# One pool of seven PSUM banks, and a plan with an order per engine, for a five-layer cross-attention kernel

## The chip, the cores and the metric

The kernel runs on one Trainium2 chip, on all 8 cores, with two batches of the 16 on each core. The cores don't talk to each other. The metric is the device time in microseconds (us) of the slowest core. On each core TensorE (PE), VectorE (DVE), ScalarE (ACT), GpSimd (POOL) and SyncE (SP) run their own instruction streams in order and are tied together by semaphores alone.

## The reference

Each batch has x (256 x 128) and a context (1601 x 128). Four parts follow each other, each with post- or pre-norm and residuals; attention has 16 heads of 8 dimensions:

```python
def _mha(q_in, kv_in, ...):
    Q, K, V = heads(q_in @ wq + bq), heads(kv_in @ wk + bk), heads(kv_in @ wv + bv)
    probs = softmax(Q @ K.T / sqrt(8))
    return (probs @ V) @ wo + bo
x = ln(x + mha(x, x));  x = ln(x + mha(x, ctx));  x = ln(x + ff(x))              # L0
x = x + causal_mha(ln(x), ln(x));  x = x + mha(ln(x), ctx);  x = x + ff(ln(x))   # L1
x = ln(x + masked_mha(x, ctx))                                                   # L2
x = ln(x + linear_attention(elu(x), elu(ctx), ctx))                              # L3
```

## The kernel before, in words

*Jobs.* A job (p, b) is attention layer p of batch b. Layers 0 and 2 are self-attention (2 is causal) with 256 keys, layers 1, 3 and 4 are cross-attention with 1601 keys (4 is masked, and the linear attention follows it). Ten jobs on a core. Heads come in pairs (one in each 64-row half of the array) and in quads of four heads.

*What a job does.* `qproj`, `kproj`, `vproj` make Q, K and V; Q and K are cut into three bf16 parts (`qsplit`, `ksplit`). `qr` and `kr` put the parts into head rows by a matmul with a 0/1 matrix, copied out by ScalarE (L1267) and VectorE (L1417); for cross jobs the keys go through DRAM instead (`kstore`, `kspread` on POOL's DMA queue). The softmax subtracts the true row maximum, so the scores are computed twice. First with the queries on the partitions: `mx` (two 512-column matmuls at L1098, one per head of a pair, into two banks), each bank reduced by VectorE (L1389 for cross, L1392 for self); `mxt` does the last 65 keys. `nm` splits the negative maxima of a quad into bf16 parts on POOL (L1614 to L1621), `mt` transposes them (L1126), and ScalarE copies them as extra rows of the queries (L1231). Then with the keys on the partitions: `st` (four matmuls at L1017 into two banks), one exponential of 128 x 1024 by ScalarE (L1212) into one of 6 SBUF slots, and `pv` (L1035) adds the products with V up in the bank `out_bank`; `qc` copies this to SBUF. When the four quads are done, `tsu0`, `tsu1`, `tat`, `op`, the norms `ln`, `nl`, the feed-forward `f0`, `f1`, `ff` and `tX`, `tT` carry x to the next layer.

*PSUM.* There are 8 banks. `out_bank` takes one. Two score tensors of two banks each alternate: step n waits until the exponential of step n-2 is done (L1005 to L1007). All other products share a ring of three banks (`WORK_BANKS`, class `Ring`, L620): each fill takes the next bank in turn, in the order of the plan, and waits until the fill three earlier was read out. `mx` and `mxt` are two fills, the other products one. The reader frees a bank by a semaphore: a reduction carries it itself, a copy is followed by a wait for its end and a `sem_inc` (L1234, L1247, L1270, L1294 and so on; such a line in the trace, as "ACTq L1270", is the release of a bank).

*What sets the order.* `make_plan` (L342) is a list scheduler that runs when the program is built. `stages(t)` (L157) gives for each task the engines that it passes and a duration on each, as `("pe", 0.26), ("dve", 1.3)` for `mx`. In each round it lists the tasks that are ready, finds the soonest, and of those at most `NEARLY` = 0.32 us later takes the one with the lowest `urgency` (L271: `mx` 1.5, `st` 5, `pv` 5, each less a lead for self-attention and for batch 0). It then books all stages of that task, on all its engines, at once:

```python
for n, (e, dur) in enumerate(stages(t)):
    if e != "dma":
        time = max(time, free[e])
        ...
        free[e] = time + dur
```

So there is one list, `PLAN`, and every engine walks it in the same order (`for task in PLAN`: L912, L976, L1193, L1359, L1557), doing its part of each task. Maxima run at most two quads ahead for each kind of attention (`more_maxima`), scores follow quad by quad (`more_scores`).

Of the kernel before, what the change touches and what calls it, by code (L numbers as in the profile page):

```python
# [28 lines left out]
B = B_ALL // CORES  # L29
# [41 lines left out]
WORK_BANKS = 3  # L71
# [85 lines left out]
def stages(t):  # L157
# [15 lines left out]
    if name == "load_ctxn":  # L173
        return [("sp", 1.3), ("bus", 5.5), ("dma", DMA_LATENCY)]
# [22 lines left out]
    if name == "nm":  # L197
        return [("dve", 0.25 if cross else 0.02), ("pool", 1.4)]
# [14 lines left out]
    if name[:2] == "ln":  # L213
        return [("dve", 1.0), ("pool", 1.0)]
# [22 lines left out]
    if name == "amask":  # L237
# [5 lines left out]
URGENCY = {"mt": 1,  "nm": 0.5, "qc": 1.5, "mx": 1.5, "mxt": 1, "st": 5,  # L243
           "pv": 5, "kv": 1.5, "phik1": 1.5, "phik2": 5, "phik3": 5, "kproj": 5, "vproj": 4}

SELF_LEAD = 2
# [5 lines left out]
LATER1 = 0  # L252

KEYS_FIRST = -4
# [11 lines left out]
MX_BACK = 1  # L266

# [73 lines left out]

def make_plan():  # L342
    plan, done, waiting = [], {}, {}
    free = {e: 0.0 for e in ("pe", "act", "dve", "pool", "sp", "bus")}
# [3 lines left out]
    ring = [0.0] * WORK_BANKS  # L348
# [5 lines left out]
    def prepare_keys(j, first):  # L354
# [35 lines left out]
    for j in jobs:  # L390
# [4 lines left out]
        for quad in range(NQUAD):  # L395
            made = [add("qr", j, quad, after=made)]
# [37 lines left out]
    def ready_time(t):  # L434

        after = list(waiting[t]) if t in waiting else []
        time = 0.0
        name, j = t[0], t[1]
        for n in range(len(work_fills(t))):

            time = max(time, ring[n] - n * BANK_APART)
        for x in after:
            if x not in done:
                return None
            time = max(time, done[x] + HOP)
# [4 lines left out]
        engine = stages(t)[0][0]  # L450
        return max(time, free["pe"]) if engine == "pe" else time
# [59 lines left out]
    while waiting:  # L511
# [6 lines left out]
        for t in waiting:  # L518
# [21 lines left out]
            options.append((time, rank, t))  # L540
        soonest = min(o[0] for o in options)
        time, _, t = min((o for o in options if o[0] <= soonest + NEARLY), key=lambda o: (o[1], o[0]))
        del waiting[t]
        plan.append(t)
        if t[0] in ("mx", "mxt"):
            max_queue[kind(t[1])].pop(0)
        if t[0] == "st":
            exp_queue.pop(0)
            exps.append(t)
        for n, (e, dur) in enumerate(stages(t)):  # L550
            if e != "dma":
                time = max(time, free[e])
                if n == 0 and len(work_fills(t)) == 2:
                    dur += max(0.0, ring[1] - time)
                free[e] = time + dur
            time += dur
            done[t] = time
            time += HOP
        for x in takes(t):
            held.add(x)  # L560
        for x in gives(t):
            held.discard(x)
            given[x] = done[t] + HOP
        fills = len(work_fills(t))
        for n in range(fills):
            ring.pop(0)
            ring.append(done[t] + HOP - (fills - 1 - n) * stages(t)[1][1] / 2)
    return plan


PLAN = make_plan()


def tasks(*names):
    return [t for t in PLAN if t[0] in names]
# [44 lines left out]
class Ring:  # L620


    def __init__(self, ready, free):
        self.ready, self.free = ready, free
        self.index = {f: n for n, f in enumerate(f for t in PLAN for f in work_fills(t))}

    def bank(self, fill):
        return self.index[fill] % WORK_BANKS

    def wait_free(self, eng, fill):  # L630
        n = self.index[fill]
        if n >= WORK_BANKS:
            eng.wait_ge(self.free[n % WORK_BANKS], n // WORK_BANKS)

    def wait_ready(self, eng, fill):
        n = self.index[fill]
        eng.wait_ge(self.ready[n % WORK_BANKS], n // WORK_BANKS + 1)

    def wait_used(self, eng, fill):

        n = self.index[fill]
        eng.wait_ge(self.free[n % WORK_BANKS], n // WORK_BANKS + 1)


def build(nc, t, out):
    with ExitStack() as ctx:
# [118 lines left out]
        k_ready = {k: Signal(sem(f"k_ready{k}"), [a[1:] + (x,) for a in tasks("kproj") if kind(a[1]) == k  # L765
                                                  for x in range(1 if masked(a[1]) else 2)]) for k in KEYS}
        v_ready = Signal(sem("v_ready"), [a[1:] for a in tasks("vproj")])
# [3 lines left out]
        q_rows = Signal(sem("q_rows"), [a[1:] for a in tasks("qr")])  # L771
        k_rows = Signal(sem("k_rows"), [a[1:] for a in tasks("kr")])
# [3 lines left out]
        quads = [a[1:] for a in tasks("nm")]  # L776
        max_ready = Signal(sem("max_ready"), [q for q in quads if kind(q[0]) == CROSS])
        max_split = Signal(sem("max_split"), [q + (n,) for q in quads for n in range(4)])
        max_placed = Signal(sem("max_placed"), [a[1:] + (n,) for a in tasks("mt") for n in range(2)])
# [9 lines left out]
        post_v = Signal(sem("post_v"), [(a[1], x) for a in PLAN for x in vector_steps(a)])  # L789
        post_g = Signal(sem("post_g"), [(a[1], x) for a in tasks("lnA", "lnB", "lnC") for x in (a[0] + ".v", a[0] + ".r")])  # L790
        phi_begun = Signal(sem("phi_begun"), [a[1] for a in tasks("phik1")])
        post_a = Signal(sem("post_a"), [(a[1], x) for a in PLAN for x in scalar_steps(a)])
        out_stored = sem("out_stored")
        ring = Ring([sem(f"work_ready{w}") for w in range(WORK_BANKS)], [sem(f"work_free{w}") for w in range(WORK_BANKS)])
# [112 lines left out]
        def _(sp):  # L907
# [4 lines left out]
            for task in PLAN:  # L912
# [22 lines left out]
                elif name == "load_ctx" and j != FIRST_CROSS:  # L935
                    prev = prev_in([a[1] for a in tasks("load_ctx")], j)

                    wait_apart(sp, v_ready.sem, v_ready.at((prev, len(VCHUNK[CROSS]) - 1)))
# [32 lines left out]
        def _(pe):  # L971
# [4 lines left out]
            for task in PLAN:  # L976
# [21 lines left out]
                full = [ring.ready[ring.bank(f)] for f in fills]  # L998
                if name == "st":
# [5 lines left out]
                    if n >= 2:  # L1005

                        pe.wait_ge(probs_ready.sem, probs_ready.at(all_steps[n - 2]))  # L1007

                    if j.p == CAUSAL:
                        for a in range(2):  # L1010
                            nc.tensor.matmul(score[n % 2][:, a, :, :], ident_bf[:], causal_k[:], start=True, stop=False)
                    rows = ALL_ROWS if masked(j) else MASK_ROW
                    for x, (tl, pr) in enumerate([(TAIL, pair), (TAIL, pair + 1)] if s == "tail" else [(tl, pair) for tl in step_tiles(s)]):
                        m = tile_rows(tl) if k == CROSS else 128
                        for a in range(2):
                            half = slice(HALF * a, HALF * a + rows)
                            last = nc.tensor.matmul(score[n % 2][0:m, a, x, :], kx[k, j.b][half, pr, 128 * tl:128 * tl + m], qx[j.b][half, pr, :],  # L1017
                                                    start=j.p != CAUSAL, stop=j.p != CAUSAL or x == 1, tile_position=(HALF * a, 0))
                    last.then_inc(scores_ready.sem, 1)
                elif name == "pv":  # L1020
                    quad, s = task[2], task[3]
                    if quad == 0 and s == 0:
                        pe.wait_ge(v_ready.sem, v_ready.at((j, len(VCHUNK[k]) - 1)))
# [162 lines left out]
        def _(act):  # L1186
# [6 lines left out]
            for task in PLAN:  # L1193
# [9 lines left out]
                if name == "st":  # L1203
# [8 lines left out]
                    nc.scalar.activation(probs[0:m, n % PROB_SLOTS, :, :, :], score[n % 2][0:m], ACT.Exp).then_inc(probs_ready.sem, 1)  # L1212
# [497 lines left out]
```

## Time and profile before

| | |
|---|---|
| median of 3 runs | 729.87 us (729.5 to 733.99) |
| profiled execution | 728.88 us |
| its span, slowest core (core 1) | 727.0 us |
| spans of the eight cores | 719.2 to 727.0 us |
| TensorE, VectorE, ScalarE, POOL busy | 87%, 72%, 66%, 23% of the span |
| DMA moved | 44.02 MB |

All rows below are of core 1 in that one execution. In rows of instructions the columns are start, length, engine, line, operation, output <- input, and in brackets the idle time of that engine just before, with what ended it. PE is a matmul, PEld the load of its stationary operand; both are TensorE. An fp32 matmul appears as two entries.

### The profile page before, as it was taken

Reading aid. Unit: us, or ns where it says so; the run is one execution under the profiler, and the core shown is the slowest. Engines: PE = TensorE matmul, PEld = TensorE weight load, DVE = VectorE, ACT = ScalarE, POOL = GpSimd, SP = SyncE. Lnnn points to the kernel's source line nnn. Section 1 sums busy time; section 2 is a strip of 40 time slices with the busy share of each in tenths; the row PEclk is TensorE's granted clock in tenths of the full one; section 3 lists DMA queues with packets and bytes.
Section 4 is the critical chain, followed back from the end, with each engine's and each line's share of the span. In section 5 each row is a group of like instructions: output and inputs, shape, how many; then the busy total and the mean of one; then the engine's idle time right before and its main releaser. Section 6 shows DMA issues by size and latency. Waiting matters only on the chain.

```text
span 727.0 us, 15940 instructions; the slowest of 8 cores (719.2 to 727.0 us)
## 1 busy us (share of the span) xinstructions
PE 634.1 (87%) x6316; PEld 290.5 (40%) x6316; DVE 525.9 (72%) x1006; ACT 478.2 (66%) x639; POOL 166.3 (23%) x343
## 2 busy tenths in 40 slices
PE   5788868989999999899898899989999999979981
PEld 3443523333354433344443344533344345423321
DVE  5585478996867667498759688668986777998704
ACT  3467614748887668668584767686885866847770
POOL 3524310605203410010110361236120220010001
PEclk9999967988999999799999999998999999987985
DMA  4228978001391200047000102851164110000000
GB/s 107 87 91 134 190 217 116 1 2 45 103 129 46 114 25 1 1 65 119 1 2 1 47 29 109 116 121 69 69 90 58 46 47 1 2 1 8 2 1 7
DMA packets 12564, 44.02 MB, mean 61 GB/s; under 512 B 1206, under 2 KB 6328, under 8 KB 12362
## 3 DMA queue, kind: packets, MB, share of 16 engines
q0 software_dynamic: 5440, 29.84, 20.9%
q1 hardware_dynamic: 6764, 12.23, 6.2%
q8 instruction: 50, 0.82, 0.5%
q10 hardware_dynamic: 288, 0.95, 0.4%
q14 instruction: 22, 0.18, 0.1%
HBM read 27.67 MB, written 15.04 MB: 59 GB/s over the span
## 4 chain that ended last, share of the span: by engine, by line
PE 54%; DVE 25%; ACT 10%; issue 5%; DMA 4%; POOL 1%; ACTq 0%; POOLq 0%; DVEq 0%; SPq 0%
DVE part_max L1389 18%; PE out_bank L1035 16%; PE work L1098 10%; PE score L1017 7%; PE work L1057 5%; ACT probs L1212 4%; DMA ctx_n<-in_ctxT_dram 3%; ACT qx L1231 3%; PE work L1078 2%; PE work L1073 2%; PE work L1112 1%; PE work L1133 1%; PE work L1126 1%; PE work L1167 1%; PE work L1174 1%
## 5 line engine op out<-in xcount | busy, mean ns | idle before, releaser
L1389 DVE TENSOR_REDUCE part_max<-work 128x1 f32<-128x512 f32 x576 | 363.6, 683 | 86.0 <-PE work L1098 80.2
L1212 ACT ACTIVATE probs<-score 128x1024 f32<-128x1024 f32 (+1 forms) x344 | 335.9, 1023 | 86.4 <-PE score L1017 76.4
L1098 PE MATMUL work<-kx,qx 51*128 51x512 bf16 (+4 forms) x896 | 196.5, 347 | 25.0 <-DVE part_max L1389 11.6
L1035 PE MATMUL out_bank<-probs,vx 128*9 128x256 f32 (+1 forms) x2752 | 191.3, 395 | 3.4 <-ACT probs L1212 2.8
L1017 PE MATMUL score<-qx,kx 51*128 51x256 bf16 (+3 forms) x1376 | 137.4, 288 | 8.0 <-ACT probs L1212 5.1
L1098 PEld LDWEIGHTS work<-kx,qx 51*128 51x128 bf16 (+1 forms) x896 | 54.9, 95 | 157.8 <-issue 70.2
L1035 PEld LDWEIGHTS out_bank<-probs,vx 128*9 128x9 f32 (+1 forms) x2752 | 58.7, 91 | 82.3 <-issue 41.9
L1017 PEld LDWEIGHTS score<-qx,kx 51*128 51x128 bf16 (+3 forms) x1376 | 63.1, 99 | 65.2 <-issue 22.4
L1231 ACT CAST qx<-work 3x512 bf16<-3x512 f32 x80 | 45.9, 574 | 36.4 <-PE work L1126 34.7
L1614 POOL CAST max_part<-neg_max 128x8 bf16<-128x8 f32 x40 | 8.3, 208 | 258.5 <-DVE neg_max L1399 202.3
L1392 DVE TENSOR_REDUCE neg_max<-work 128x2 f32<-128x512 f32 x64 | 41.5, 687 | 20.5 <-PE work L1098 18.4
L1057 PE MATMUL work<-q_part,pick_q 128*128 128x256 bf16 x240 | 39.4, 312 | 15.1 <-DVE q_part L1408 9.6
L1267 ACT ACTIVATE qx<-work,ones_q 128x512 bf16<-128x512 f32 x40 | 27.5, 687 | 31.8 <-PE work L1057 30.9
L1628 POOL TENSOR_SCALAR var_eps<-mean_var 128x2 f32<-128x2 f32 x16 | 3.5, 222 | 159.1 <-DVE mean_var L1469 159.1
L1057 PEld LDWEIGHTS work<-q_part,pick_q 128*128 128x128 bf16 x240 | 23.7, 109 | 29.9 <-issue 9.9
L896 POOL TENSOR_TENSOR k_full<-k_full,k_part 128x400 f32<-128x400 f32 (+1 forms) x24 | 23.1, 962 | 36.8 <-ACT k_part L1292 36.3
L1440 DVE RECIPROCAL recip<-work 128x16 f32<-128x16 f32 x20 | 5.0, 252 | 25.4 <-PE work L1133 25.1
L898 POOL TENSOR_TENSOR k_part<-k_full,k_part 128x400 bf16<-128x400 f32 (+1 forms) x24 | 22.4, 934 | 0.6
L1417 DVE TENSOR_SCALAR kx<-work,ones_k 128x512 bf16<-128x512 f32 x16 | 12.0, 749 | 14.4 <-PE work L1057 14.2
L1383 DVE TENSOR_REDUCE part_max<-work 128x4 f32<-128x260 f32 x48 | 18.3, 421 | 3.6 <-PE work L1098 3.3
L1226 ACT COPY quad_out<-out_bank 128x256 f32<-128x256 f32 x28 | 10.4, 371 | 14.3 <-PE out_bank L1035 12.8
L1126 PE MATMUL work<-ident_bf,max_part 128*3 128x128 bf16 x320 | 16.9, 231 | 2.7 <-DVE part_max L1389 0.8
(143 smaller groups left out, 534.5 us busy)
## 6 DMA issues: line engine op xcount, KB each, us to landing
kx<-k_parts POOLq DMA_DIRECT2D x12, 1200.8 KB, 16.0
k_parts<-k_part POOLq DMA_DIRECT2D x6, 1200.8 KB, 6.7
k_parts<-k_part POOLq DMA_DIRECT2D x6, 800.5 KB, 4.9
ctx_n<-in_ctxT_dram SPq DMA_DIRECT2D x5, 800.5 KB, 7.2
k_parts<-k_part POOLq DMA_DIRECT2D x6, 400.2 KB, 4.5
w_rest<-in_w_rest_dram SPq DMA_DIRECT2D x2, 930.0 KB, 12.4
phi<-in_mask_dram SPq DMA_DIRECT2D x2, 800.5 KB, 7.9
ctx_n<-in_ctx_dram SPq DMA_DIRECT2D x2, 768.0 KB
```

What stands on the lines that cost most here:

```text
L896: ops.tensor_tensor(f, f, part[:, 0, :], ALU.subtract).then_inc(split.sem, 1)
L898: ops.tensor_tensor(part[:, 2, :], f, part[:, 1, :], ALU.subtract).then_inc(split.sem, 1)
L1017: last = nc.tensor.matmul(score[n % 2][0:m, a, x, :], kx[k, j.b][half, pr, 128 * tl:128 * tl + m], qx[j.b][half, pr, :], start=j.p != CAUS ...
L1035: last = nc.tensor.matmul(out_bank[HEAD_SUMS * h4:HEAD_SUMS * h4 + VW, :], vx[k, j.b][0:m, tl, 4 * quad + h4, :], probs[0:m, slot, a, pair ...
L1057: last = nc.tensor.matmul(banks[0][:, SQ * x:SQ * x + SQ], pick[:, 2 * quad + x, c, :, :], src[:, c, :], start=c == 0, stop=c == 2)
L1098: return nc.tensor.matmul(o_, qx[j.b][half, pair, 128 * i:128 * i + 128], kx[k, j.b][half, pair, at:at + n], start=j.p != CAUSAL, stop=sto ...
L1126: last = nc.tensor.matmul(banks[0][HALF * a:HALF * a + 3, at:at + 128], max_part[:, slot, i, 2 * x + a, :], ident_bf[:], start=True, stop= ...
L1212: nc.scalar.activation(probs[0:m, n % PROB_SLOTS, :, :, :], score[n % 2][0:m], ACT.Exp).then_inc(probs_ready.sem, 1)
L1231: nc.scalar.copy(qx[j.b][HALF * a:HALF * a + 3, 2 * quad:2 * quad + 2, :], bank[HALF * a:HALF * a + 3, :].rearrange("p (h n) -> p h n", h= ...
L1267: nc.scalar.activation(qx[j.b][:, 2 * quad:2 * quad + 2, :].rearrange("p h n -> p (h n)"), bank[:], ACT.Identity, bias=ones_q[:, 0:1]).the ...
L1389: nc.vector.tensor_reduce(part_max[:, slot - 2, h4, i, c:c + 1], s[:], AX_X, ALU.max).then_inc(free, 1)
L1392: nc.vector.tensor_reduce(neg_max[:, slot, :, h4:h4 + 1], s[:].rearrange("q (i n) -> q i n", i=QT), AX_X, ALU.max, negate=True).then_inc(f ...
```

## The change

The two score tensors and the ring become one array of seven banks. `work_fills` lists `st` as a task with two fills, and a bank for each fill is chosen when the plan is made: a score step takes the neighbouring pair that is free soonest, any other product the bank that is free soonest, with a fixed preference among equals. Up to three score steps may be out (`OUT`), and at most three fills of maxima (`MX_BANKS`). The planner no longer books all stages of a task at once: a task whose first stage is placed goes into `begun`, its next stage is an option of its own, with a rank of at most `HELD_RANK` = -4 unless it is `st`, `mx` or `mxt`, and each engine gets its own list `ORDER[engine]`, which it walks. `qr` and `kr` of a quad no longer wait in the plan for the quad before to be copied out, only for its matmuls to be placed ("begun"). Ranks and some durations are other ones: `st` 4, self-attention lead 1, batch 1 of layer 1 later by 1, first cross keys -6, `nm` and `ln` on POOL 1.25 and 1.15. At run time a fill waits for the release of the fill that had its bank before: the exponential if that was a score step, else the bank's own semaphore. Signals are counted in the order of the engine that gives them; `v_ready` becomes four semaphores, one for each kind and batch. The instructions that compute are the same, in number and shape.

```diff
-WORK_BANKS = 3
+WORK_BANKS = 7
+MX_BANKS = 3
+OUT = 3
+PREFER = [6, 5, 4, 3, 2, 1, 0]
...
-    if t[0] in ("mx", "mxt"):
+    if t[0] in ("mx", "mxt", "st"):
         return [t + (0,), t + (1,)]
...
-        return [("dve", 0.25 if cross else 0.02), ("pool", 1.4)]
+        return ([("dve", 0.25)] if cross else []) + [("pool", 1.25)]
...
-        return [("dve", 1.0), ("pool", 1.0)]
+        return [("dve", 1.0), ("pool", 1.15)]
...
+U_MX = 1.5
+U_ST = 4
+U_PV = 5
-SELF_LEAD = 2
+SELF_LEAD = 1
-LATER1 = 0
+LATER1 = 1
-KEYS_FIRST = -4
+KEYS_FIRST = -6
+HELD_RANK = -4
...
+def choose_banks(t, until):
+    n = len(work_fills(t))
+    if t[0] == "st":
+        w = min(range(WORK_BANKS - 1), key=lambda w: (max(until[w:w + 2]), until[w] + until[w + 1]))
+        return [w, w + 1]
+    return sorted(range(WORK_BANKS), key=lambda w: (until[w], PREFER[w]))[:n]
...
-                made = [add("kr", j, quad, after=made)]
+                add("kr", j, quad, after=made + ([("begun", ("kr", j, quad - 1))] if quad else []))
...
-                if len(exps) >= 2:
-                    time = max(time, done[exps[-2]] + HOP)
+                if len(exps) >= OUT:
+                    if exps[-OUT] not in done:
+                        continue
+                    time = max(time, done[exps[-OUT]] + HOP)
...
+        for t, (n, time) in begun.items():
+            if t[0] == "st" and t != scores_left[0]:
+                continue
+            options.append((max(time, free[stages(t)[n][0]]), urgency(t) if t[0] in ("st", "mx", "mxt") else min(urgency(t), HELD_RANK), t, n))
+        soonest = min(options)
+        engine = stages(soonest[2])[soonest[3]][0]
+        time, _, t, n = min((o for o in options if stages(o[2])[o[3]][0] == engine and o[0] <= soonest[0] + NEARLY), key=lambda o: (o[1], o[0]))
...
+        order[engine].append(t)
...
+class Banks:
...
     def wait_free(self, eng, fill):
-        n = self.index[fill]
-        if n >= WORK_BANKS:
-            eng.wait_ge(self.free[n % WORK_BANKS], n // WORK_BANKS)
+        old = self.before[fill]
+        if old is not None and old[0] == "st":
+            eng.wait_ge(self.probs_ready.sem, self.probs_ready.at(old[1:4]))
+        elif old is not None:
+            self.wait_used(eng, old)
...
-        score = [ctx.enter_context(nc.psum_tensor(f"score{i}", [128, 2, 2, SQ], F32)) for i in range(2)]
-        work = [ctx.enter_context(nc.psum_tensor(f"work{i}", [128, 512], F32)) for i in range(WORK_BANKS)]
+        work_banks = ctx.enter_context(nc.psum_tensor("work", [128, WORK_BANKS, 512], F32))
+        work = [work_banks[:, w, :] for w in range(WORK_BANKS)]
...
-            for task in PLAN:
+            for task in ORDER["pe"]:
...
-                    if n >= 2:
-                        pe.wait_ge(probs_ready.sem, probs_ready.at(all_steps[n - 2]))
+                    for f in fills:
+                        ring.wait_free(pe, f)
```

## Rows read from the trace of the kernel before

**Rows 1.** The slowest core: span and mean granted TensorE clock.
```profile
core 1: 727.0 us, clock 0.918
```
**Rows 2.** The page, busy us (share of the span) and instructions of each engine.
```profile
PE 634.1 (87%) x6316; PEld 290.5 (40%) x6316; DVE 525.9 (72%) x1006; ACT 478.2 (66%) x639; POOL 166.3 (23%) x343
```
**Rows 3.** The chain that ended last, shares of the span by engine.
```profile
PE 54%; DVE 25%; ACT 10%; issue 5%; DMA 4%; POOL 1%; ACTq 0%; POOLq 0%; DVEq 0%; SPq 0%
```
**Rows 4.** Stretches of 20 us: length, busy time by engine, PEclk, DMA share, GB/s.
```profile
100.00:120.00 20.00, 14.43 (x73) 6.05 (x73) 14.94 (x28) 5.36 (x10) 2.10 (x6) 0.67 0.83 155
...
140.00:160.00 20.00, 18.13 (x184) 6.41 (x186) 19.47 (x34) 10.89 (x12) 6.25 (x8) 0.93 0.01 2
...
360.00:380.00 20.00, 20.00 (x212) 8.42 (x212) 12.88 (x21) 15.57 (x19) 2.41 (x12) 1.00 0.01 2
...
640.00:660.00 20.00, 15.95 (x136) 5.45 (x128) 17.69 (x41) 10.10 (x14) 1.73 (x6) 0.72 0.03 8
```
**Rows 5.** Waits of weight loads (PEld): us in total, times, longest us.
```profile
PEld work L1098 <- DVE part_max L1389: 57.1, 133, 1.2
...
PEld score L1017 <- ACT probs L1212: 21.4, 46, 1.2
...
PEld work L1098 <- ACTq L1234: 10.1, 19, 1.0
...
PEld work L1057 <- ACTq L1234: 0.2, 1, 0.2
```
**Rows 6.** Waits of matmuls (PE), in the same columns.
```profile
PE work L1098 <- DVE part_max L1389: 11.6, 40, 0.9
...
PE score L1017 <- ACT probs L1212: 5.1, 14, 0.9
PE work L1098 <- ACTq L1234: 3.7, 11, 0.7
...
PE work L1078 <- ACTq L1247: 0.2, 1, 0.2
```
**Rows 7.** Timeline, the first maxima and query rows of layer 1.
```profile
85.69 0.12 PEld L1098 LDWEIGHTS work<-kx,qx 51*128 51x128 bf16 x2 [0.29 <-ACT qx L1267]
...
107.64 1.29 DVE L1389 TENSOR_REDUCE part_max<-work 128x1 f32<-128x512 f32 x2 [0.96 <-PE work L1098]
107.88 0.98 PEld L1057 LDWEIGHTS work<-q_part,pick_q 128*128 128x128 bf16 x6 [0.79 <-ACTq L1270]
107.89 1.46 PE L1057 MATMUL work<-q_part,pick_q 128*128 128x256 bf16 x6 [0.28 <-ACTq L1270]
...
109.39 0.69 ACT L1267 ACTIVATE qx<-work,ones_q 128x512 bf16<-128x512 f32 x1 [1.60 <-PE work L1057]
```
**Rows 8.** Timeline, stretches in which the maxima of cross jobs set the pace.
```profile
138.67 9.91 DVE L1389 TENSOR_REDUCE part_max<-work 128x1 f32<-128x512 f32 x16 [0.28 <-PE work L1098]
...
157.46 2.40 PE L1098 MATMUL work<-kx,qx 51*128 51x512 bf16 x4 [0.21 <-DVE part_max L1389]
158.06 0.10 PEld L1098 LDWEIGHTS work<-kx,qx 51*128 51x128 bf16 x1 [0.50 <-DVE part_max L1389]
...
309.31 0.10 PEld L1098 LDWEIGHTS work<-kx,qx 51*128 51x128 bf16 x2 [0.43 <-issue]
```
**Rows 9.** Timeline, the hand-over of x from layer 0 to layer 1, batch 0.
```profile
76.42 1.94 ACT L1212 ACTIVATE probs<-score 128x1024 f32<-128x1024 f32 x2 [0.18 <-ACT qx L1231]
76.62 0.44 PE L1154 MATMUL work<-ident,x_nat 128*128 128x128 f32 x2
...
78.24 0.38 ACT L1301 COPY x_t<-work 128x256 f32<-128x256 f32 x1
```
**Rows 10.** Waits of VectorE and ScalarE: us in total, times, longest us.
```profile
DVE part_max L1389 <- PE work L1098: 80.2, 99, 4.1
ACT probs L1212 <- PE score L1017: 76.4, 115, 2.2
```
**Rows 11.** Timeline, one `pv` step at the lower clock and one at the full clock.
```profile
304.80 1.90 PE L1035 MATMUL out_bank<-probs,vx 128*9 128x256 f32 x16
...
308.33 1.05 PE L1035 MATMUL out_bank<-probs,vx 128*9 128x256 f32 x16
```

More of the change, by code:

```diff
@@ L449, in ready_time @@
             time = max(time, given.get(x, 0.0))
-        engine = stages(t)[0][0]
-        return max(time, free["pe"]) if engine == "pe" else time
+        return time
     def rows_made(j, quad):
@@ L510, in make_plan @@
     exps = []
-    while waiting:
+    bank_of, begun = {}, {}
+    while waiting or begun:
         for k in KEYS:
@@ L539, in make_plan @@
                 rank += MX_BACK
[L540 to L558, printed above, removed]
@@ L559, in make_plan @@
-        for x in takes(t):
-            held.add(x)
+            options.append((max(time, free[stages(t)[0][0]]), rank, t, 0))
+        scores_left = [t for t in begun if t[0] == "st"]
+        for t, (n, time) in begun.items():
[4 more added lines that the diff above has]
+        engine = stages(soonest[2])[soonest[3]][0]
@@ new lines, in make_plan @@
+        time, _, t, n = min((o for o in options if stages(o[2])[o[3]][0] == engine and o[0] <= soonest[0] + NEARLY), key=lambda o: (o[1], o[0]))
+        todo = stages(t)
+        if n == 0:
+            del waiting[t]
+            plan.append(t)
+            for x in takes(t):
+                held.add(x)
+            if t[0] in ("mx", "mxt"):
+                max_queue[kind(t[1])].pop(0)
+            if t[0] == "st":
+                exp_queue.pop(0)
+                exps.append(t)
+        else:
+            del begun[t]
@@ new lines, in make_plan @@
+        dur = todo[n][1]
+        fills = work_fills(t)
+        if n == 0:
+            for x, w in enumerate(choose_banks(t, until)):
+                if len(fills) == 2:
+                    dur += max(0.0, until[w] - time - dur)
+                until[w] = HELD
+                bank_of[fills[x]] = w
+            if t[0] in ("mx", "mxt"):
+                max_fills += fills
+        order[engine].append(t)
+        time += dur
+        free[engine] = time
+        if n == 0:
+            first_end[t] = time
@@ L561, in make_plan @@
+        n += 1
+        while n < len(todo) and todo[n][0] == "dma":
+            time += HOP + todo[n][1]
+            n += 1
+        if n < len(todo):
+            begun[t] = (n, time + HOP)
+            continue
+        done[t] = time
         for x in gives(t):
             held.discard(x)
[L563 to L575, printed above, removed]
+            given[x] = time + HOP
+        for x, f in enumerate(fills):
+            freed[f] = until[bank_of[f]] = time + HOP - (0 if t[0] == "st" else (len(fills) - 1 - x) * dur / 2)
+    return plan, order, bank_of
+PLAN, ORDER, BANK_OF = make_plan()
+def tasks(*names, on=None):
+    return [t for t in (ORDER[on] if on else PLAN) if t[0] in names]
 def vector_steps(t):
@@ L997, in _ @@
                 banks = [work[ring.bank(f)] for f in fills]
-                full = [ring.ready[ring.bank(f)] for f in fills]
+                full = [ring.ready[ring.bank(f)] for f in fills if name != "st"]
                 if name == "st":
@@ L1192, in _ @@
             rest_loaded = False
-            for task in PLAN:
+            for task in ORDER["act"]:
                 name, j = task[0], task[1]
@@ L1555, in _ @@
             own = (setup_pool, N_SETUP_POOL)
-            for task in PLAN:
+            for task in ORDER["pool"]:
                 name, j = task[0], task[1]
```

110 lines of the change are left out of this document (66 added, 44 removed).

## The prediction, made before the change was run

> **What bounds the kernel now.** I read the cores first: core 1 is the slowest, and its trace is the one used [rows 1]. Then the busy times: TensorE 634.1 us, VectorE 525.9, ScalarE 478.2 of a 727.0 us span [rows 2]. No engine fills the span. The chain that ended last says the same: 54% on TensorE, 25% on VectorE, 10% on ScalarE, 5% hand-over [rows 3]. The bound moves, so the third view is the table by stage [rows 4]. From 140 to 160 us VectorE is busy 19.47 of 20: the maxima set the pace. From 360 to 380 TensorE shows 20.00 and VectorE only 12.88: the reader is to see that one engine's full stretch is the other's slack. From 100 to 120 neither is full (14.43 and 14.94) and the clock stands at 0.67. So the time is lost in hand-overs, where each of two engines waits for the other. The fourth view is what TensorE waits for, by two measures: the start of a weight load [rows 5] and the start of a matmul [rows 6]. The first is larger, because a weight load may wait while the matmul before it is still counted as running.
>
> Both lists are mostly lists of banks. Three sorts:
>
> A. A product that waits for a bank of the ring, other than a maximum behind a maximum: the bank is held by something that ScalarE or VectorE has not yet read out. In [rows 5] these are 41 lines, from 10.1 us down to 0.2, that make 59.9 us; in [rows 6] 26 lines, from 3.7 down to 0.2, that make 20.7.
> B. A score step that waits for the exponential two steps back: 21.4 us; by [rows 6] 5.1.
> C. A maximum that waits for older maxima: 57.1; by [rows 6] 11.6.
>
> A comes from the ring of three. A maximum takes two banks and any other product one, so with the two in turn, each single product gets the bank of the single product before it. [Rows 7] show it: the query rows wait 0.79 us for ScalarE's copy of the rows before (its sem_inc is L1270), ScalarE then waits 1.60 us for these rows, and VectorE 0.96 us for the maxima behind them. Three engines go round one loop.
>
> **The change, part by part.** All sums are against the profiled execution: 728.9 us, 1.9 more than its span; the median of the runs is 729.87, 1.0 more. I predict on the median.
>
> 1. *Seven banks instead of 3 + 4.* The instructions of the work stay: same matmuls, same copies, same DMAs. Only what they wait for changes. C stays: three maxima banks at most are out, as now, and where VectorE runs without a gap (16 reductions in 9.91 us, 0.62 each [rows 8]) it is the bound and a longer queue buys nothing. A goes nearly whole, as a single product may take any of four other banks; what is late next is the copy itself, 0.69 us on ScalarE [rows 7], or VectorE. B goes where a third step finds a pair of banks (a third step out means six banks of seven). The gain of A + B is at least what the matmuls' own idle time shows, 20.7 + 5.1 = 25.8 us, if all of it lies on the path, and at most what the weight loads show, 59.9 + 21.4 = 81.3. Not all lies on the path: VectorE holds 25% of the chain [rows 3], and there TensorE's waits are free. 75% of each end gives 19 to 61. I take 22, near the lower end, because a weight load that waits beside a running matmul loses little.
>
> 2. *Waits per score step.* A step now waits for each of its two banks, not once for an older step: 344 waits more. Two loads with a free-bank wait ahead of each take 0.10 us together [rows 8], so a wait already met costs 0 to 0.05 us, 0 to 17 us in all. Behind it on TensorE stand the probability products and the next maxima. I take 0: the load runs beside the matmul before it. If that cover is gone, it is 17.
>
> 3. *An order per engine.* Now ScalarE copies in TensorE's order. [Rows 9] show the price: the transposes of x start at 76.62 and take 0.44, but their copy starts at 78.24, behind two exponentials, 1.2 us late; the next layer's queries hang on it. In the new plan a started task's copy ranks ahead (HELD_RANK -4 against 4 for scores). A layer's hand-over has five such ScalarE copies (att_t, yt or x_t, q_full and its part, qx), and there are ten layer-batches: 50 copies by 0 to 1.2 us, 0 to 60. Most lie beside the other batch's work; uncovered are the stretches in which both engines fall short, as 640 to 660 [rows 4]. I take 8 of them at 0.6: 5 us. The price on the other side is an exponential held back by a copy, 0.38 to 0.69 us [rows 7, 9], where scores are the path (the 10% on ScalarE): 0 to 5 us; I take 1. DMA issues move too: key stores on POOL and loads on SP may pass steps they now queue behind. This does not count at the start: the first cross maxima wait for the query rows of ScalarE (L1267), not for keys (first line of [rows 7]). 0, with 0 to 3 us either way.
>
> 4. *Ranks (scores 4 for 5, self-attention lead 1 for 2, batch 1 of layer 1 later by 1), durations of POOL steps.* No row prices these. They move work between stretches, and a stretch's slack bounds them: in 640 to 660 TensorE works 15.95 of 20 us [rows 4], so a shift that fills or opens such a stretch is 4 us either way. I take 0.
>
> 5. *Ends.* The closing run of one batch, and the first loads, have no bank waits to lose: 0.
>
> Sum: -22 + 0 - 5 + 1 + 0 = -26. 728.9 - 26 = 702.9, on the median 703.9: **704 us**, 3.6% less.
>
> On the measure of TensorE: [rows 8] show four matmuls counted busy for 2.40 us while the weight load of each waits 0.50 for VectorE; so the 634.1 us hold idle time. The Trainium skill (Perfetto Trace Analysis, Identifying the Most-Contended Engine) states that matmul busy time is no good measure of the distance to the limit, as the instructions are pipelined. The trace agrees here, by that 0.50. If busy time were real, 25.8 us would be the most to win; by the rule 81.3 is.
>
> **The rivals.**
>
> *R1, no change to speak of.* VectorE is the real bound, and the maxima keep their three banks. For it: 19.47 of 20 in 140 to 160, and C is the largest TensorE wait for a bank that a single line names [rows 5]. Against it: over the span VectorE waits 80.2 us in 99 waits for TensorE's maxima [rows 10], so it is not fed. If only the loops as in [rows 7] open, the first query rows of ten layer-batches with two waits of 0.28 us each [rows 7], 6 us go: 724.
>
> *R2, slower: scores tied to slow copies.* Today a score step waits for nothing but an exponential. Sharing lets a score pair follow a bank whose copy is queued on ScalarE behind an exponential (two take 1.94 us [rows 9]) or on VectorE behind two reductions (1.29 [rows 7]), and TensorE, in order, stops everything behind it. The plan's times choose the banks, and the real ones differ: at the low clock a product step takes 1.90 us, not 1.05 [rows 11]. A wait costs 0.5 to 1.2, say 0.9. With 344 steps, the gain of 26 is gone at 29 such waits, 1 in 12; at 1 in 6 (57, 51 us) the time is 729.9 + 25 = 755. Against it: the choice takes the banks free soonest, and ScalarE is idle 76.4 us for scores already [rows 10].
>
> *R3, the larger gain.* The feeding of VectorE is the prize: 80.2 us, of which this plan takes half beside the 22 of part 1: 729.9 - 40 - 22 = 668. For it: [rows 7]; against it: in 360 to 380 TensorE is full, and a starved VectorE costs nothing there.
>
> *R4, the clock.* The mean grant of 0.918 [rows 1] over two levels, 2.4 and 1.2 GHz, puts 2 x (1 - 0.918) = 16% of the span, 119 us, at the lower one. It fell after stretches in which TensorE worked in short pieces with waits: 0.67 in 100 to 120, 0.72 in 640 to 660 [rows 4]. If products spread over more banks come in shorter pieces, and the low share grows by a quarter, 30 us more run at half speed, 15 us at most: 704 + 15 = 719. The Trainium skill (TensorE: Matmul & The Clock Gate, A second HAM failure mode: psum-queue depth-cycling) describes such a case: cycling through PSUM banks each iteration lets TensorE idle briefly and often, and the clock swings. No row here shows it with more banks; I hold it for the lesser chance, since [rows 7] lose their clock in the waits that the change takes out.
>
> **How the numbers follow.** Forecast, 690 to 719: 0.54. R3, below 690: 0.14. R4: 0.08, about 719. R1, 722 to 733: 0.11. R2: 0.13. About 1% (7 us) is what a measurement of this kernel can tell from no change. Faster by over 1%, below 722.6: 0.54 + 0.14 + most of R4 = 0.74; within 1%: 0.12; slower: 0.14. The range reaches into R3 to 676 and takes in R1 up to 738; some 0.09 and 0.11 stay outside. The likeliest's own range is 690 to 719.
>
> **What would show it.** Right: A under 15 us of weight-load waits (59.9 now), B under 8, C still near 57; VectorE's wait for maxima near 55; clock 0.92 or higher; span near 702. The copy of [rows 9] starts within 0.6 us of its product. Wrong: score steps waiting for lines that end in sem_inc (R2); VectorE's idle time unchanged (R1) or halved (R3); clock under 0.90 (R4).

## The result, and the profile after

The changed kernel takes 694.99 us, the median of 4 runs (692.7 to 697.3), beside 730.53 for the kernel before (729.5 to 733.99): a ratio of 0.9506, with an interval of 0.946 to 0.9551. That is 4.9% less. The number predicted was 704 us. All ratios below are against runs of the kernel before on the same chip. A few runs of some kernels fell into a slower state of the chip; the ratios leave them out, the medians in us do not. Line numbers have moved: `mx` is L1167 now, `st` L1086, the exponential L1283, the reductions of cross maxima L1460.

The slowest core and its clock, which answer to [rows 1], and the page's busy times, which answer to [rows 2]:

```profile
core 6: 692.8 us, clock 0.945
```
```profile
PE 594.6 (86%) x6305; PEld 278.8 (40%) x6316; DVE 532.2 (77%) x1006; ACT 477.5 (69%) x639; POOL 165.4 (24%) x343
```

TensorE is busy 39.5 us less with the same instructions (11 of its 6316 matmuls left no record in this trace), VectorE 6.3 us more, ScalarE as long as before. What TensorE is not busy is almost unchanged: 727.0 - 634.1 = 92.9 us before, 692.8 - 594.6 = 98.2 after. So the time was found inside TensorE's busy time. Its groups by shape show where; first the maxima's products of the kernel before (busy us, mean ns of one, idle before them), then those of after:

```profile
L1098 PE MATMUL work<-kx,qx 51*128 51x512 bf16 x384 | 109.6, 415 | 13.7 <-DVE part_max L1389 7.2 <-ACTq L1234 1.8 <-ACTq L1270 1.1
L1098 PE MATMUL work<-kx,qx 54*128 54x512 bf16 x192 | 55.3, 409 | 6.1 <-DVE part_max L1389 2.1 <-DVEq L1519 0.8 <-ACTq L1234 0.7
L1098 PE MATMUL work<-kx,qx 51*128 51x256 bf16 x128 | 21.6, 275 | 2.7 <-ACTq L1294 1.2 <-ACTq L1234 1.0 <-DVEq L1420 0.4
```
```profile
L1167 PE MATMUL work<-kx,qx 51*128 51x512 bf16 x384 | 90.4, 405 | 8.2 <-issue 3.1 <-DVE part_max L1460 2.7 <-ACT probs L1283 1.3
L1167 PE MATMUL work<-kx,qx 54*128 54x512 bf16 x192 | 47.2, 384 | 1.7 <-ACT probs L1283 0.5 <-DVE part_max L1460 0.4
L1167 PE MATMUL work<-kx,qx 51*128 51x256 bf16 x128 | 19.3, 274 | 1.5 <-issue 1.0
```

The length of one differs by some 6% at most. But the 704 of them cover 109.6 + 55.3 + 21.6 = 186.5 us before and 156.9 after. By these rows the matmuls overlap more than they did: where the second of two has to wait for its bank, the stretch that they cover is longer, and all of it counts as busy. The single records of the trace bear this out. Before, 373 of the 704 come directly behind one of the same shape. For 231 of these the weight load waits for nothing, and they start 0.04 us after the one ahead, on the mean; 106 wait for the reduction at L1389 and start 0.48 us after it; 36 wait for other things. In e10 (below), which is as fast as after and has all its records, 298 of 363 wait for nothing. I call the sum of the three busy times "the maxima's cover" below. The clock has its part in the 39.5 us too: busy time times mean clock is 634.1 x 0.918 = 582 before and 594.6 x 0.945 = 562 after, so by this estimate some 20 of the 39.5 us are waits that are gone and the rest is the clock. Why the clock rose is not shown: no run sets it by itself.

The stretches of [rows 4], the waits of weight loads of [rows 5] and those of matmuls of [rows 6], all of after:

```profile
100.00:120.00 20.00, 16.44 (x121) 7.37 (x122) 13.57 (x25) 10.66 (x14) 2.10 (x6) 0.61 0.84 144
140.00:160.00 20.00, 18.54 (x234) 7.74 (x230) 17.92 (x32) 14.82 (x18) 12.17 (x10) 0.91 0.01 3
360.00:380.00 20.00, 19.19 (x177) 6.96 (x178) 14.97 (x24) 12.16 (x17) 3.22 (x16) 1.00 0.00 1
640.00:660.00 20.00, 18.97 (x252) 9.58 (x250) 12.76 (x21) 15.34 (x20) 0.80 (x4) 1.00 0.01 2
```
```profile
PEld work L1086 <- ACT probs L1283: 29.0, 65, 1.7
PEld work L1167 <- DVE part_max L1460: 25.3, 63, 0.9
...
PEld work L1086 <- DVE part_max L1460: 13.4, 29, 1.1
PEld work L1167 <- ACT probs L1283: 12.5, 29, 1.1
```
```profile
PE work L1086 <- ACT probs L1283: 12.8, 31, 1.1
```

By the sorts of the prediction: A is 10.1 us in 24 waits, from 59.9 in 122 [rows 5]. B, the first line, has not shrunk from 21.4 but stands at 29.0. C has halved, 57.1 to 25.3. A fourth sort is new, call it X: scores behind a maximum's or a copy's bank, and maxima behind an exponential. The last two lines of the fence are most of its 29.0 us in 65 waits. The start of layer 1, the place of [rows 7], and the hand-over of [rows 9], in the timeline of after:

```profile
68.73 0.41 PE L1223 MATMUL work<-ident,x_nat 128*128 128x128 f32 x2 [1.73 <-DVE x_nat L1554]
...
69.67 0.38 ACT L1372 COPY x_t<-work 128x256 f32<-128x256 f32 x1
```
```profile
105.27 3.75 PE L1126 MATMUL work<-q_part,pick_q 128*128 128x256 bf16 x18
...
106.77 0.69 ACT L1338 ACTIVATE qx<-work,ones_q 128x512 bf16<-128x512 f32 x1 [1.05 <-PE work L1126]
```

The loop of [rows 7] is open: the query rows of three quads run as 18 matmuls in one piece, where the copies used to let them through a quad at a time. The copy of x starts 0.94 us after the start of its transposes, 1.62 before, and 0.53 us after their end, 1.18 before. What VectorE waits for, against [rows 10]:

```profile
DVE part_max L1460 <- PE work L1167: 50.2, 59, 5.6
```

### The profile page after: what moved, and what is told of

It reads as the page before. It is cut to its first block and busy times, and to the rows that moved or that the text cites. A ratio compares the mean times of both kernels' runs of the same rounds, so it can differ in the third digit from the quotient of the medians.

```text
span 692.8 us, 16288 instructions; the slowest of 8 cores (682.5 to 692.8 us)
## 1 busy us (share of the span) xinstructions
PE 594.6 (86%) x6305; PEld 278.8 (40%) x6316; DVE 532.2 (77%) x1006; ACT 477.5 (69%) x639; POOL 165.4 (24%) x343
## 5 line engine op out<-in xcount | busy, mean ns | idle before, releaser
L1460 DVE TENSOR_REDUCE part_max<-work 128x1 f32<-128x512 f32 x576 | 358.8, 683 | 53.7 <-PE work L1167 50.2
L1283 ACT ACTIVATE probs<-work 128x1024 f32<-128x1024 f32 (+1 forms) x344 | 338.1, 1026 | 84.8 <-PE work L1086 73.7
L1104 PE MATMUL out_bank<-probs,vx 128*9 128x256 f32 (+1 forms) x2752 | 187.1, 387 | 1.2 <-ACT probs L1283 0.6
L1167 PE MATMUL work<-kx,qx 51*128 51x512 bf16 (+4 forms) x896 | 165.7, 337 | 12.1 <-issue 4.1
L1086 PE MATMUL work<-qx,kx 51*128 51x256 bf16 (+3 forms) x1376 | 131.6, 277 | 26.6 <-ACT probs L1283 12.8
L1086 PEld LDWEIGHTS work<-qx,kx 51*128 51x128 bf16 (+3 forms) x1376 | 55.9, 96 | 96.7 <-issue 32.7
L1167 PEld LDWEIGHTS work<-kx,qx 51*128 51x128 bf16 (+1 forms) x896 | 47.3, 94 | 117.1 <-issue 68.8
L1126 PE MATMUL work<-q_part,pick_q 128*128 128x256 bf16 x240 | 35.9, 317 | 11.8 <-DVE q_part L1479 10.8
L1126 PEld LDWEIGHTS work<-q_part,pick_q 128*128 128x128 bf16 x240 | 26.3, 113 | 21.7 <-issue 13.5
L1297 ACT COPY quad_out<-out_bank 128x256 f32<-128x256 f32 x28 | 10.5, 375 | 10.1 <-PE out_bank L1104 9.5
```

The lines of the kernel that those rows point to most:

```text
L1086: last = nc.tensor.matmul(score[a][0:m, x, :], kx[k, j.b][half, pr, 128 * tl:128 * tl + m], qx[j.b][half, pr, :], start=j.p != CAUSAL, sto ...
L1104: last = nc.tensor.matmul(out_bank[HEAD_SUMS * h4:HEAD_SUMS * h4 + VW, :], vx[k, j.b][0:m, tl, 4 * quad + h4, :], probs[0:m, slot, a, pair ...
L1126: last = nc.tensor.matmul(banks[0][:, SQ * x:SQ * x + SQ], pick[:, 2 * quad + x, c, :, :], src[:, c, :], start=c == 0, stop=c == 2)
L1167: return nc.tensor.matmul(o_, qx[j.b][half, pair, 128 * i:128 * i + 128], kx[k, j.b][half, pair, at:at + n], start=j.p != CAUSAL, stop=sto ...
L1460: nc.vector.tensor_reduce(part_max[:, slot - 2, h4, i, c:c + 1], s[:], AX_X, ALU.max).then_inc(free, 1)
```

## The experiments

The theories that the runs were to tell apart: T1, later P, the shared banks pay; T2, later O, the order per engine pays; T3, the gain needs ranks that fit the new planner; and F, most of it is in the picked constants, which any structure would have taken. Twelve kernels ran. In the table, "busy" is TensorE's busy time and "idle" the span less that, both in us, on the slowest core of the profiled execution.

| kernel | banks | constants | ratio (95%) | busy | idle | maxima's cover |
|---|---|---|---|---|---|---|
| before | 4 + 3 in turn | its own | 1 | 634.1 | 92.9 | 186.5 |
| e4 | 4 + 3 in turn | of after | 1.0107 (1.0067, 1.0147) | 638.8 | 99.2 | 187.1 |
| e6 | 4 + 3 in turn | fitted | 0.9964 (0.9937, 0.9991) | 628.2 | 97.8 | 179.7 |
| e2, order per engine | 4 + 3 in turn | of before | 1.0234 (1.0183, 1.0286) | 642.1 | 102.9 | 186.8 |
| e7, order per engine | 4 + 3 in turn | fitted | 0.9819 (0.9782, 0.9856) | 633.7 | 82.4 | 193.9 |
| e9 | 4 + 3, soonest | fitted | 0.9914 (0.9884, 0.9945) | 634.5 | 90.6 | 185.3 |
| e1 | 7 shared | of before | 1.0116 (1.0048, 1.0183) | 614.6 | 124.8 | 159.1 |
| e5 | 7 shared | fitted | 0.9471 (0.942, 0.9523) | 601.2 | 95.5 | 158.9 |
| e3, order per engine | 7 shared | of before | 0.9991 (0.9961, 1.0021) | 609.5 | 116.3 | 160.7 |
| after, order per engine | 7 shared | its own | 0.9506 (0.946, 0.9551) | 594.6 | 98.2 | 156.9 |
| e8, order per engine | 7 shared | one moved | 0.988 (0.9839, 0.992) | 611.5 | 106.5 | 158.9 |
| e12, order per engine | 7 shared | one moved | 0.9764 (0.9732, 0.9795) | 608.6 | 104.0 | 160.3 |
| e10, order per engine | 7 shared, 2 out | of after | 0.9506 (0.9469, 0.9542) | 599.0 | 97.4 | 155.4 |
| e11, order per engine | 7 shared | refitted | 0.9562 (0.9528, 0.9597) | 596.6 | 97.8 | 157.5 |

**One part at a time (e1 to e4).** e1 has the seven banks and three steps out, but books all stages of a task at once again, lets `qr` and `kr` wait for the copies of the quad before, and has the ranks of before (main edits, against the kernel after):

```diff
-            options.append((max(time, free[stages(t)[0][0]]), rank, t, 0))
...
-        order[engine].append(t)
...
+    order = {e: [t for t in plan if any(x == e for x, _ in stages(t))] for e in ("pe", "act", "dve", "pool", "sp")}
...
-U_ST = 4
-SELF_LEAD = 1
-LATER1 = 1
-KEYS_FIRST = -6
+U_ST = 5
+SELF_LEAD = 2
+LATER1 = 0
+KEYS_FIRST = -4
```

> Seven banks shared and up to three score steps out, but one order for all engines and the old ranks, as in the kernel before. Theory T1 (the banks pay: step 1 of the prediction): 704 to 712 us, the waits for banks held by copies below 15 us. Rival T2 (the order per engine pays): 724 to 731. Rival T3 (the ranks pay, fitted to the new planner): 722 to 735.

Measured: 740.72 us, 1.2% slower than before. e2 has the order per engine, but parted banks and the same old ranks (main edits, against after):

```diff
-OUT = 3
+OUT = 2
-        w = min(range(WORK_BANKS - 1), key=lambda w: (max(until[w:w + 2]), until[w] + until[w + 1]))
+        w = min((0, 2), key=lambda w: max(until[w:w + 2]))
-    return sorted(range(WORK_BANKS), key=lambda w: (until[w], PREFER[w]))[:n]
+    return [4 + (RING[0] + x) % 3 for x in range(n)]
```

> An order per engine with each stage placed by itself, but two score tensors of two banks and a ring of three in turn, two score steps out, and the old ranks. T1: 722 to 729 us (step 3 of the prediction, 4 us), the waits for banks held by copies still above 35 us. T2: 700 to 710. T3: 722 to 735.

Measured: 748.62 us, 2.3% slower. e3 is the kernel after with the four ranks of before, e4 the kernel before with the four of after:

```diff
-U_ST = 4
-SELF_LEAD = 1
-LATER1 = 1
-KEYS_FIRST = -6
+U_ST = 5
+SELF_LEAD = 2
+LATER1 = 0
+KEYS_FIRST = -4
```

> The changed kernel with the four old ranks (scores 5, self-attention lead 2, batch 1 of layer 1 not later, first cross keys -4). T1 and T2: 693 to 705 us, as the ranks bring nothing of their own. T3: 718 to 732, most of the gain gone.

> The kernel before with the four new ranks alone. T1 and T2: 726 to 735 us. T3, if the ranks were good by themselves: 700 to 715; if they fit only the new planner: 728 to 745.

Measured: e3 729.94 us, no change; e4 739.53 us, 1.1% slower. Both are where T3 had them; e1 and e2 are slower than any of the three theories allowed. No part pays by itself, and the two large ones together pay nothing with the old ranks, though between e1 and e3 the order per engine gains 1.2% on the shared banks. Yet e1 and e3 have lost the waits A (13.0 and 12.9 us) nearly as well as after has, and their maxima's cover is nearly as short. Where e1 gives it back, its stretches and VectorE's waits show (columns as in [rows 4] and [rows 10]); of each, before comes first, then e1:

```profile
200.00:300.00 100.00, 92.65 (x930) 43.24 (x929) 67.42 (x140) 71.55 (x103) 21.28 (x51) 0.99 0.26 57
300.00:400.00 100.00, 92.51 (x925) 43.00 (x921) 76.70 (x149) 65.60 (x90) 9.78 (x36) 0.96 0.22 34
```
```profile
200.00:300.00 100.00, 88.91 (x919) 39.90 (x923) 54.11 (x106) 72.81 (x101) 19.95 (x47) 0.97 0.28 59
300.00:400.00 100.00, 82.70 (x768) 40.36 (x760) 67.71 (x141) 53.88 (x79) 10.15 (x34) 0.90 0.23 34
```
```profile
DVE recip L1440 <- PE work L1133: 25.1, 8, 20.8
```
```profile
DVE recip L1482 <- PE work L1173: 65.3, 7, 32.0
```

From 200 to 300 us VectorE works 54.11 of 100 us, 67.42 before, and from 300 to 400 TensorE falls short as well, with 82.70 against 92.51. VectorE's waits for the end of a job are 65.3 us, 25.1 before, nearly all in two: 27.0 us up to 302.67, and 32.0 up to 720.61 in the closing run (20.8 before, 35.8 in e3, 18.3 in after). As I read it, this order has no maxima left to put there; no run sets that by itself. TensorE's idle time rose by 31.9 us, and that is more than the cover gained.

**The constants fitted to each structure (e5 to e7, e9).** If a plan must be fitted to its banks, e1 was unfair to them. So ten to fourteen of the planner's constants were chosen anew in each structure, for the earliest end by the plan's own forecast. e5 is e1 with the following (`HELD_RANK` does nothing in its planner):

```diff
-U_MX = 1.5
-U_ST = 5
-LATER = 0
-LATER1 = 0
-KEYS_FIRST = -4
-BANK_APART = 0.1
-EXP_WINDOW = 0.5
-BATCH_LEAD = 0.5
-MX_BACK = 1
-HELD_RANK = -4
+U_MX = -0.5
+U_ST = 4.0
+LATER = 1.0
+LATER1 = 3.0
+KEYS_FIRST = -2.0
+BANK_APART = 0.2
+EXP_WINDOW = 1.25
+BATCH_LEAD = 0.75
+MX_BACK = 3.0
+HELD_RANK = -3.0
```

> e1_banks_alone again (seven shared banks, three score steps, one order for all engines), with ten of the planner's constants chosen anew for this very structure, by the end time that the plan itself forecasts. No instruction is added or taken out. Theory P (the seven banks pay once the order of the tasks is fitted to them, orders per engine are not needed): 690 to 705 us, ratio 0.945 to 0.965, and VectorE's wait for maxima falls from 80 us to below 60. Theory O (an order per engine is needed for the gain): 718 to 735 us, ratio 0.985 to 1.005, with the copies of the sort in rows 9 still late and VectorE's wait above 65 us.

Measured: 694.17 us. Theory P's number, without any order per engine. VectorE's wait for maxima is 56.4 us. Against e1, TensorE's middle is full again:

```profile
200.00:300.00 100.00, 92.18 (x993) 41.18 (x1002) 65.97 (x133) 76.03 (x108) 23.61 (x54) 1.00 0.31 71
300.00:400.00 100.00, 91.54 (x946) 42.35 (x944) 82.77 (x167) 66.13 (x91) 11.74 (x42) 0.97 0.25 43
```

e6 and e7 do the same for the kernel before and for e2 (the main edits):

```diff
-LATER = 0
-MAX_WINDOW = 10
-MX_BACK = 1
+LATER = 3.0
+MAX_WINDOW = 24.0
+MX_BACK = 2.5
```
```diff
-U_PV = 5
-KEYS_FIRST = -4
-NEARLY = 0.32
+U_PV = 10.0
+KEYS_FIRST = 0.0
+NEARLY = 0.38
```

> The kernel before, banks and order for all engines unchanged, with twelve of its planner's constants chosen anew by the end time that the plan forecasts. Theory F (most of the gain is in the picked constants, which any structure would have taken): 695 to 712 us, ratio 0.95 to 0.975. Theories P and O (the six split banks bound what an order can reach): 720 to 733 us, ratio 0.985 to 1.003, and the sum of the bank waits A stays at 50 us or more of 60.

> e2_orders_alone again (an order per engine, scores in their fixed pairs of banks, a ring in turn for the rest), with fourteen of the planner's constants chosen anew by the end time that the plan forecasts. Theory O (the order per engine is what pays, once fitted): 695 to 715 us, ratio 0.95 to 0.98. Theory P (the banks are what pays): 722 to 740 us, ratio 0.99 to 1.015, with bank waits A at 45 us or more.

Measured: e6 730.4 us, which theory F did not expect; e7 718.63, between what O and P expected. The waits A stay at 65.5 and 49.3 us. So with parted banks and fitted constants, an order per engine is 1.5% faster than one order for all (0.9819, 0.9964), by less idle time (82.4 us), while the maxima's cover stays at 193.9. e9 takes e5 and parts its seven banks, with a free choice inside each part and eleven constants fitted to that (the main edits):

```diff
-OUT = 3
+OUT = 2
-        w = min(range(WORK_BANKS - 1), key=lambda w: (max(until[w:w + 2]), until[w] + until[w + 1]))
+        w = min((0, 2), key=lambda w: max(until[w:w + 2]))
-    return sorted(range(WORK_BANKS), key=lambda w: (until[w], PREFER[w]))[:n]
+    return sorted(range(4, WORK_BANKS), key=lambda w: (until[w], PREFER[w]))[:n]
```

> e5_banks_fitted with the seven banks parted again: four for score steps in two fixed pairs, three for everything else, each still chosen as the one free soonest, and two score steps out instead of three. One order for all engines; eleven of the planner's constants chosen anew for this structure in the same way as in e5. Theory M (what pays is that scores and the other products share one pool): 712 to 726 us, ratio 0.972 to 0.992, TensorE busy 620 us or more with the 704 maxima products of 51 and 54 rows at 175 us or more (186.5 before, 158.9 in e5), bank waits A at 40 us or more. Theory N (choosing the bank that is free soonest, in place of a fixed turn, is enough): 690 to 705 us, ratio 0.945 to 0.963, maxima products at 165 us or less.

Measured: 726.64 us. Theory M holds, at its upper end; theory N falls. The groups by shape of e9 are nearly those of before again, and so are its waits for weight loads (A 56.2 us in 135 waits):

```profile
L1138 PE MATMUL work<-kx,qx 51*128 51x512 bf16 x384 | 108.9, 417 | 11.2 <-DVE part_max L1431 4.5 <-ACT qx L1309 1.5 <-ACTq L1276 1.3
L1138 PE MATMUL work<-kx,qx 54*128 54x512 bf16 x192 | 54.1, 404 | 6.1 <-DVE part_max L1431 4.2
```
```profile
PEld work L1138 <- DVE part_max L1431: 56.6, 140, 1.2
PEld work L1057 <- ACT probs L1254: 27.0, 67, 0.8
```

So neither the number of banks (seven in both) nor the choice of the soonest makes the difference. What e5 has more is that scores and the rest may borrow from each other (and a third step out, which bought nothing in e10): 0.9914 against 0.9471, 4.4% of the time before. Idle time is no larger in e9 (90.6 us, 95.5 in e5); the whole difference lies in TensorE's busy time, which is 33.3 us longer in e9, and its cover is 26.4 us longer. The size hangs on two picked orders, and the next runs show that neighbouring orders differ by nearly as much. What does not hang on the pick is the cover, and with it busy time times clock, as estimated above: 559 to 569 us in the eight kernels with shared banks, 576 to 590 in the six with parted ones. What a longer search would find on parted banks stays open.

**How far the gain hangs on the one order (e8, e12).** Of the kernel after, one constant moved a little to either side:

```diff
-NEARLY = 0.32
+NEARLY = 0.3
```
```diff
-NEARLY = 0.32
+NEARLY = 0.34
```

> The kernel after with one constant of the planner moved a little: a task that can start 0.30 us after the soonest one still competes by rank, instead of 0.32 us. All parts of the change and all other constants stay. Theory S (the constants fit the structure, a small shift costs little): 692 to 703 us, ratio 0.945 to 0.962. Theory Q (the gain is that of one picked order among many that the same parts give, and a shift loses a good share of it): 708 to 722 us, ratio 0.967 to 0.987, with the loss spread over the maxima's waits and no sort of bank wait grown by more than 10 us.

> The shift of e8_after_shifted to the other side: a task up to 0.34 us later than the soonest competes by rank, instead of 0.32 us. Theory Q (one picked order among many): 705 to 722 us, ratio 0.963 to 0.987, with TensorE's busy time within 15 us of the 595 of the kernel after and the loss in its idle time. Theory S (e8 was bad luck, constants near the chosen ones do as well): 692 to 703 us, ratio 0.945 to 0.962.

Measured: e8 723.83 us and e12 715.54. Theory Q holds, and e8 lost a little more than it allowed: three quarters of the gain for a shift of 0.02 us. No sort of bank wait moved much in e8 (A 11.0, B 31.1, C 28.9, X 27.3), and the maxima's cover is as short. Its page row, its second hundred us, and that of after:

```profile
PE 611.5 (85%) x6316; PEld 284.3 (40%) x6316; DVE 531.5 (74%) x1006; ACT 477.0 (66%) x639; POOL 164.4 (23%) x343
```
```profile
100.00:200.00 100.00, 88.11 (x883) 34.20 (x882) 83.44 (x146) 65.00 (x81) 30.23 (x49) 0.85 0.30 67
```
```profile
100.00:200.00 100.00, 90.35 (x967) 38.91 (x966) 86.12 (x157) 73.10 (x92) 30.17 (x47) 0.91 0.30 63
```

84 matmuls fewer are done in that stretch, at a clock of 0.85 and not 0.91; the core's mean is 0.914 and not 0.945. Busy time times clock is 611.5 x 0.914 = 559, level with the 562 of after. So by this estimate the 16.9 us of busy time that e8 has more are the clock, and 8.3 us more are idle time. e12 is alike, though its loss had been expected in idle time: 14.0 us more of busy time, at a clock of 0.928 (608.6 x 0.928 = 565), and 5.8 us more of idle time. Whether the clock fell because the order has holes, or the holes grew at the lower clock, no run here tells: none set the clock by itself.

**The third score step, and a try to go on (e10, e11).**

```diff
-OUT = 3
+OUT = 2
```

> The kernel after with at most two score steps out instead of three. Seven shared banks, an order per engine and all ranks stay. Theory W (the third step out is part of the gain, as the prediction's step 1 has it for the sort B): 700 to 712 us, ratio 0.957 to 0.974. Theory X (the third step buys nothing; scores in three pairs only take banks from the maxima): 690 to 700 us, ratio 0.944 to 0.957, and the waits that cross the two kinds of product (scores behind copies and reductions, maxima behind exponentials) fall below 20 us from 29.

Measured: 697.18 us, 0.9506, the ratio of after to the fourth digit. The third step out buys nothing (theory X), but not for the reason given: X stays at 28.1 us. e11 refits after by six constants:

```diff
-CLOSING = 2.2
-KEYS_FIRST = -6
-BANK_APART = 0.1
-MAX_WINDOW = 10
-HELD_RANK = -4
-NEARLY = 0.32
+CLOSING = 4.2
+KEYS_FIRST = -5.0
+BANK_APART = 0.2
+MAX_WINDOW = 2.0
+HELD_RANK = -3.0
+NEARLY = 0.3
```

> The kernel after with six of the planner's constants chosen anew by the end time that the plan forecasts, which gains it 4 us by that forecast. Theory P: 686 to 696 us, ratio 0.938 to 0.952, a little ahead of the kernel after or level with it. If the plan's forecast no longer tells orders apart at this size: 696 to 712 us.

Measured: 700.62 us, not ahead: the plan's forecast does not tell orders apart at 4 us. No kernel here beats the one after beyond doubt; e5 is level with it.

## Why the prediction came near, and where it was wrong

*What bounds the kernel* held: hand-overs, and waits that hide in TensorE's busy time. In e1, at nearly the clock of before (0.922), the maxima's cover alone fell by 27.4 us, more than the 25.8 that the matmuls' own idle time allowed. The rule of the Trainium skill that the prediction cites (Perfetto Trace Analysis, Identifying the Most-Contended Engine) agrees with that. One reading was off by a step: the 0.96 us in [rows 7] are VectorE's wait for the maxima ahead of those query rows, and for the maxima behind them it waits 0.88.

*Step 1, seven banks, -22.* The place was right: A went from 59.9 to 10.1 us. The size depends on what the step left out. With the constants of before the banks cost 9 us (e1, by the medians); with constants fitted to them they give 38, where a fit without them gives 2 (e5 and e6). The sentence that failed is that the waits, less a share for VectorE's part of the chain, become time: in e1 the cover shrank by 27.4 us and idle time grew by 31.9. Two details failed too. B did not go under 8 but to 29.0, and e10 shows that a third step is no part of the gain. C did not stay at 57 but halved, and it follows the shared banks: 28.7 in e5, 56.6 in e9. It was held fixed as VectorE's own pace, yet most of the waits inside the cover of before, 106 of 142, are of this sort.

*Step 2, 344 more waits, 0.* No run has these waits alone. e9 waits for each of two banks as well and is not slower than the kernel before, so no run speaks against the 0. What sharing did bring is X, 65 waits of 0.45 us, which the sum had at nothing and R2 had as its danger.

*Step 3, an order per engine, -4.* With the seven banks it is worth nothing between two kernels whose constants were picked for them: e5 has one order and after has five, and the two are level (0.942 to 0.9523, and 0.946 to 0.9551). With the old ranks it is worth 1.2% on the shared banks (e1 to e3), and it costs 2.3% on the parted ones (e2). Fitted on parted banks it brings 1.8%, against 0.4% for a fit alone (e7, e6). These differences are no larger than those between two orders of one structure, so its own worth stays open. The copy of x did come sooner, by 0.68 us, and within the 0.6 us of its product's end that was forecast.

*Step 4, ranks and durations, 0 with 4 either way.* This is the step that failed most. "A stretch's slack bounds them" holds for one shift in one stretch; here an order is another one from the first changed choice to the end. Between e3 and after only four ranks differ, and they are 4.9% apart, some 35 us. A shift of 0.02 us in one constant costs 3.7% (e8) or 2.6% (e12).

*Step 5, ends, 0.* Nearly right for this order: VectorE's longest wait at the end of a job, in the closing run, is 18.3 us, 20.8 before. With the old ranks it is 35.8 (e3), so the ends hang on step 4 too.

So 704 came near 695 with the gain put down to the wrong steps: -22 to the banks and -4 to the orders, where it belongs to the banks and the ranks together, and to neither alone. That the number was so near is in part luck: the same parts with the old ranks take 729.94 us, and with one constant beside the chosen one 715.54 or 723.83.

*The rivals.* R1 and R3 fell: VectorE's wait for maxima went from 80.2 to 50.2 us, close to the 55 forecast. R2's waits came, 65 of them, over its point of 29, but at 0.45 us and not 0.9, and beside other work; e1 is slower, but by idle time and not by them (36.6 us in 75 waits, 124.8 idle). R4 fell: the clock rose to 0.945. By the Trainium skill (TensorE: Matmul & The Clock Gate, A second HAM failure mode: psum-queue depth-cycling), cycling through the banks each iteration can make the clock swing. No run here shows that shared banks do so: on their slowest cores the eight kernels with shared banks have 0.914 (e8) to 0.948, the six with parted ones 0.897 to 0.931.

## What to carry to other kernels

A wait that disappears from the trace becomes time only if the order has work to put in its place: measure a structural change with the order refitted to it, and refit the old structure in the same way, or the comparison says nothing of the structure. When a plan places thousands of tasks greedily, treat each change of its constants as a new draw, and price it so (here six constants made 0.6%, one made 2.6 or 3.7%, four 4.9% and ten 6.4%) even when its nearest stretch has only 4 us to give. Look for bank waits in the cover of the same matmuls by shape, not only in an engine's idle time: 186.5 us before and 156.9 after, and in all fourteen kernels it tells parted banks from shared ones.

## What had not been expected of the hardware

Much of the waiting for banks stands in the trace as busy time. The same 704 matmuls, each of the same length within a tenth, cover 180 to 194 us in the six kernels with parted banks and 155 to 161 in the eight with shared ones. The Trainium skill (Perfetto Trace Analysis, Matmul Optimizations) asks that all eight PSUM banks be used, for more work in flight. All kernels here have all eight in use; what differs is who may use them, and that came to 4.4% between e9 and e5, each with its own fitted order.
